# A gated attention and mixture-of-experts block: four blocks of 512 tokens, a first block in two halves, and a product kept in PSUM

### Which function is being tuned?

```python
# 1. x = x + tanh(g_xattn) * wkv(decay, first, layernorm(x), ctx), a recurrence along the steps:
ww = u + kt
q = jnp.maximum(pp, ww)
e1 = jnp.exp(pp - q)
e2 = jnp.exp(ww - q)
y_t = (e1 * aa + e2 * vt) / (e1 * bb + e2)
...
# 2. x = x + tanh(g_ffn) * moe(layernorm(x)), float32:
scores = jax.nn.softmax(logits.astype(jnp.float32), axis=-1)
topk_w, topk_idx = jax.lax.top_k(scores, K)
...
for e in range(E):
    g = h @ w_gate[e].T
    u = h @ w_up[e].T
    out = jax.nn.silu(g) * u @ w_down[e].T
    y = y + cw[:, e:e + 1].astype(x.dtype) * out
```

### What does the change do?

The tokens go in four blocks of 512. The first block is cut into two units of 256 tokens (`UNITS`): the first nine feature tiles run for the first unit, then the same nine for the second, then the other thirteen tiles for all 512 tokens (`STEPS_OF_0`), and `WORK` lists every step. The head runs on the first unit alone, channel half by channel half; the second unit's part of it runs between the first unit's nine tiles, and the slots of the next block begin after these. In the head, VectorE takes over the weighing of v, and GpSimd waits for stated points of VectorE's work before its own large operations. The product of silu and up goes to PSUM, over up, and back to SBUF with the second multiplication. In the later blocks ScalarE does the normalisations and copies the first step, quotients are taken two sequences at a time, and x has two buffers in place of a copy. The small constants come in one array. The hardware loop is gone: the blocks are written out. The core of the diff:

```diff
-MAIN = 384
 TOK = 512
-BLOCKS = (TOKENS - TOK) // MAIN + 1
+BLOCKS = TOKENS // TOK
...
-EARLY = 9
-EARLY_LN = 3
-DVE_SPLITS = (10, 11, 13, 14)
-EXP_SLOTS = (3, 18)
-RECIPS = 6
+EARLY = 4
+LEAD = 9
+RECIPS = 5
...
+UNITS = tuple((0, h * TOK // 2, TOK // 2) for h in range(2)) + tuple((b, 0, TOK) for b in range(1, BLOCKS))
+STEPS_OF_0 = ([(0, j, 0, TOK // 2) for j in range(LEAD)] + [(0, j, TOK // 2, TOK // 2) for j in range(LEAD)]
+              + [(0, j, 0, TOK) for j in range(LEAD, TILES)])
+WORK = STEPS_OF_0 + [(b, j, 0, TOK) for b in range(1, BLOCKS) for j in range(TILES)]
+FIRST = (0, LEAD) + tuple(len(STEPS_OF_0) + (b - 1) * TILES for b in range(1, BLOCKS))
+ENDS = tuple(len(STEPS_OF_0) + b * TILES for b in range(BLOCKS))
+SPREAD = {n: u for u in range(2) for n in range(FIRST[u], FIRST[u] + 4)}
+SPLITS = {4: 0, 5: 1, 6: 2, 7: 4, 8: 6, 9: 8, 10: 9, 11: 11, 12: 13, 13: 14, 14: 16, 15: 18, 16: 19, 17: 20, 18: 21,
+          19: 22, 20: 24, 21: 25}
+DVE_SPLITS = (10, 13, 15, 17, 19, 21)
+SPLIT_AT = {n: j for j, n in SPLITS.items()}
...
+def slot_of(n):
+    b = WORK[n][0]
+    if b + 1 == BLOCKS or n < LEAD:
+        return None, None
+    return b + 2, n - (LEAD if b == 0 else ENDS[b - 1])
...
-        x_x1 = sb("x_x1", [P, CC * TOK])
+        x_x1 = [sb(f"x_x1_{i}", [P, CC * TOK]) for i in range(2)]
...
+                by_h(n, ps_gate[:, n % 2, 0:w], 0).then_inc(gate_done.sem, 1)
+                if n >= 2:
+                    pe.wait_ge(act_ready.sem, n - 1)
+                by_h(n, ps_up[:, n % 2, 0:w], 1).then_inc(up_done.sem, 1)
...
+                if n == LEAD - 4:
+                    turn_x1(1)
+                if n == LEAD - 2:
+                    turn_h(1)
+                if n == LEAD - 1:
+                    logits(1)
+                if n == LEAD:
+                    turn_cw(1)
+                    spread_cw(LEAD)
+                    spread_cw(LEAD + 1)
...
+            def normalise(u, dst, src, mrs_done, norm_done):
+                act.wait_ge(mrs_done.sem, mrs_done.at(u))
+                for i in range(RUNS):
+                    nc.scalar.activation(dst[:, i, :], src[:, i, :], ACT.Identity, bias=minus_mrs[:, i:i + 1],
+                                         scale=rs[:, i:i + 1]).then_inc(norm_done.sem, 1)
...
+            pool.wait_ge(sum_a.sem, sum_a.at(0))
+            for c in range(CC):
+                head_weigh_new(0, c)
+            for c in range(CC):
+                head_numerator(0, c)
+            pool.wait_ge(sum_b.sem, sum_b.at(1, 1))
...
-                nc.vector.tensor_tensor(a, a, ps_up[:, j % 2, 0:width(b)], ALU.mult).then_inc(gu_ready.sem, 1)
+                if n in SPREAD:
+                    nc.vector.tensor_tensor(a, a, up, ALU.mult).then_inc(gu_ready.sem, 1)
+                    dve.wait_ge(gu_ready.sem, n + 1)
+                    u = SPREAD[n]
+                    dve.wait_ge(cw_spread.sem, 4 * u + (n - FIRST[u]) // 2 * 2 + 2)
+                    nc.vector.tensor_tensor(a, a, spread_of(n), ALU.mult).then_inc(act_ready.sem, 1)
...
+                    nc.vector.tensor_tensor(up, a, up, ALU.mult).then_inc(gu_ready.sem, 1)
+                    dve.wait_ge(gu_ready.sem, n + 1)
+                    dve.wait_ge(cw_in[n % 2].sem, cw_arrived(n))
+                    nc.vector.tensor_tensor(a, up, cw_b[:, n % 2, 0:w], ALU.mult).then_inc(act_ready.sem, 1)
...
+            def head_sums(u, c, sums_done):
+                nc.vector.tensor_tensor_scan(half(b_h, u, c), decay[:, c * TOK:c * TOK + UNITS[u][2]],
+                                             half(e1_h, u, c), 0.0, ALU.mult, ALU.add).then_inc(sums_done.sem, 1)
...
+            def head_denominator(u, c):
+                dve.wait_ge(sum_b.sem, sum_b.at(u, c + 1))
+                dve.wait_ge(e2_ready.sem, e2_ready.at(u, c + 1))
+                nc.vector.tensor_tensor(half_runs(den0, u, c)[:, :, 1:STEPS], half_runs(b_h, u, c)[:, :, 0:STEPS - 1],
+                                        half_runs(e2_den, u, c)[:, :, 1:STEPS], ALU.add).then_inc(den_ready.sem, 1)
+            def head_weigh(u, c):
+                dve.wait_ge(head_v_in[u].sem, 16)
+                dve.wait_ge(sum_b.sem, sum_b.at(u, c + 1))
+                nc.vector.tensor_tensor(half(e1_h, u, c), half(e1_h, u, c), half(v_a, u, c),
+                                        ALU.mult).then_inc(ev_ready.sem, 1)
+            def head_weighed_sums(u, c):
+                dve.wait_ge(ev_ready.sem, ev_ready.at(u, c + 1))
+                dve.wait_ge(den_ready.sem, den_ready.at(u, c + 1))
+                head_sums(u, c, sum_a)
+            def head_invert(u, c):
+                dve.wait_ge(den_ready.sem, den_ready.at(u, c + 1))
+                part = half_runs(den0, u, c)[:, :, 1:STEPS]
+                nc.vector.reciprocal(part, part).then_inc(rden_ready.sem, 1)
+            def head_x1(u, c):
+                num = half_runs(num_y, u, c)[:, :, 1:STEPS]
+                dve.wait_ge(rden_ready.sem, rden_ready.at(u, c + 1))
+                dve.wait_ge(num_ready.sem, num_ready.at(u, c + 1))
+                nc.vector.tensor_tensor(num, num, half_runs(den0, u, c)[:, :, 1:STEPS], ALU.mult).then_inc(y_ready.sem, 1)
+                dve.wait_ge(y_ready.sem, y_ready.at(u, c + 1))
+                dve.wait_ge(y0_ready.sem, y0_ready.at(u, c + 1))
+                dve.wait_ge(head_x_in[u].sem, 16)
+                nc.vector.scalar_tensor_tensor(half(x_of(0), u, c), half(num_y, u, c), g_tanh[:, 0:1],
+                                               half(x_of(0), u, c), ALU.mult, ALU.add).then_inc(x1_new.sem, 1)
+            def head_split_h(u, i, n):
+                t = (seq0(u) + i) * STEPS
+                dve.wait_ge(h_hi_ready.sem, h_hi_ready.at(u, i + n))
+                nc.vector.tensor_tensor(h_lo[:, :, t:t + n * STEPS].rearrange("p c (n t) -> p c n t", n=n),
+                                        ps_tok[:, lane(u, i):lane(u, i) + n, :].rearrange("p n (c t) -> p c n t", c=CC),
+                                        h_hi[:, :, t:t + n * STEPS].bitcast(F32).rearrange("p c (n t) -> p c n t", n=n),
...
+            for c in range(CC):
+                head_new_sums(0, c)
+            for c in range(CC):
+                head_denominator(0, c)
+            for c in range(CC):
+                head_weigh(0, c)
+            for c in range(CC):
+                head_weighed_sums(0, c)
+            for c in range(CC):
+                head_invert(0, c)
+            for c in range(CC):
+                head_x1(0, c)
+            head_new_sums(1, 0)
+            h_statistics(0)
+            normalise_h(0)
+            for i in range(runs_of(0)):
+                head_split_h(0, i, 1)
+            head_new_sums(1, 1)
+            head_denominator(1, 0)
+            differences(0)
+            head_denominator(1, 1)
+            route(0)
+            for c in range(CC):
+                head_weigh(1, c)
+            for n in range(len(WORK)):
+                tile(n)
+                if n == 0:
+                    for c in range(CC):
+                        head_weighed_sums(1, c)
+                if n in (1, 2):
+                    head_invert(1, n - 1)
+                if n == LEAD - 5:
+                    for c in range(CC):
+                        head_x1(1, c)
+                if n == LEAD - 4:
+                    h_statistics(1)
+                if n == LEAD - 3:
+                    normalise_h(1)
+                if n == LEAD - 2:
+                    head_split_h(1, 0, runs_of(1))
+                if n == LEAD - 1:
+                    differences(1)
+                    route(1)
+                u, slot = slot_of(n)
+                if u is not None:
+                    mix(u, slot)
```

More of the change, by code:

```diff
@@ L66, with __init__, at, seq0 @@
 class Signal:
[L69 to L101, removed]
+    def __init__(self, sem, counts):
+        self.sem, self.counts = sem, counts
+    def at(self, u, k=None):
+        return sum(self.counts[:u]) + (self.counts[u] if k is None else k)
+def seq0(u):
+    return UNITS[u][1] // STEPS
+def runs_of(u):
+    return UNITS[u][2] // STEPS
+def lane(u, i):
+    return 2 * i if u == 0 else i
+def bank_mates(u, i):
+    return i + 1 if u == 0 else min(runs_of(u), i // 2 * 2 + 2)
+def unit_of(n):
+    return FIRST.index(n) if n in FIRST else None
+def slot_of(n):
[3 more added lines that the diff above has]
+    return b + 2, n - (LEAD if b == 0 else ENDS[b - 1])
+def program(nc, x_tok, x_chan, v_chan, w_all, consts, out):
     cw_rows = nc.dram_tensor("cw_rows", (BLOCKS, EXPERTS, TOK), F32, kind="Internal").ap()
@@ L165, in flat @@
[L165 to L174, removed]
+        bn = sb("bn", [P, RUNS, 6])
+        mv = sb("mv", [P, RUNS, 2])
+        var_eps = sb("var_eps", [P, RUNS])
+        rs = sb("rs", [P, RUNS])
+        minus_mrs = sb("minus_mrs", [P, RUNS])
+        lmax = sb("lmax", [P, RUNS])
+        lsub = sb("lsub", [P, RUNS, EXPERTS])
@@ L223, in wait_w_lo, with cw_arrived @@
```

(264 more changed lines are left out.)

738 lines of the change are left out of this document (401 added, 337 removed).

### Where does the old version spend its time?

The page is one execution under the profiler, slowest core; times in us unless marked ns, Lnnn a source line. Parts: engine busy times, 40 slices in busy tenths (PEclk is TensorE's granted clock), DMA queues, the critical chain, the costliest instruction groups (busy, mean ns, idle before and its releaser), DMA issues. The chain is left out here.

```text
span 452.3 us, 6633 instructions
## 1 busy us (share of the span) xinstructions
PE 403.6 (89%) x2174; PEld 376.3 (83%) x2174; DVE 281.6 (62%) x540; ACT 176.3 (39%) x318; POOL 193.4 (43%) x158
## 2 busy tenths in 40 slices
PE   0117999879999999999999999899889999999996
PEld 0106998859999999999999999789889988888884
DVE  2987678795456698457499744669964543233333
ACT  1505566422545423362732354353224433332231
POOL 1679558963234633323532423373332333332232
PEclk9999999988999999999999999999989999999999
DMA  7127545411143322115232214422111232221221
GB/s 229 51 70 243 159 141 158 132 41 55 54 117 114 87 67 61 66 49 154 68 86 62 70 52 97 140 86 67 54 54 51 68 104 71 70 67 51 70 71 46
DMA packets 25466, 40.21 MB, mean 89 GB/s; under 512 B 4240, under 2 KB 18384, under 8 KB 25440
## 3 DMA queue, kind: packets, MB, share of 16 engines
q1 hardware_dynamic: 22000, 33.59, 24.8%
q10 hardware_dynamic: 3440, 6.29, 4.7%
HBM read 37.64 MB, written 2.23 MB: 88 GB/s over the span
## 5 line engine op out<-in xcount | busy, mean ns | idle before, releaser
L631 POOL TENSOR_TENSOR a_lo<-a,a_hi 128x384 fp32r<-128x384 f32 (+1 forms) x110 | 122.6, 1115 | 221.9 <-ACT a_hi L546 221.9
L844 DVE TENSOR_TENSOR a<-a,ps_up 128x384 f32<-128x384 f32 (+1 forms) x110 | 63.5, 577 | 126.7 <-PE ps_up L320 110.5
L546 ACT CAST a_hi<-a 128x384 fp32r<-128x384 f32 (+1 forms) x110 | 58.9, 536 | 201.9 <-DVE a L851 194.2
L315 PE MATMUL ps_gate<-h_hi,w_hi 128*128 128x384 f32 (+1 forms) x220 | 79.0, 359 | 0.2 <-ACT a L534 0.2
L315 PE MATMUL ps_up<-h_hi,w_hi 128*128 128x384 f32 (+1 forms) x220 | 77.2, 351 | 0.3 <-DVE a L844 0.3
L316 PE MATMUL ps_up<-h_hi,w_lo 128*128 128x384 f32 (+1 forms) x220 | 77.1, 350 | 0.0
L316 PE MATMUL ps_gate<-h_hi,w_lo 128*128 128x384 f32 (+1 forms) x220 | 77.0, 350 | 0.0
L315 PE MATMUL ps_y<-a_hi,w_hi 128*128 128x384 f32 (+1 forms) x220 | 76.5, 348 | 0.2 <-ACT a_hi L546 0.2
L316 PE MATMUL ps_y<-a_hi,w_lo 128*128 128x384 f32 (+1 forms) x220 | 76.3, 347 | 0.0
L851 DVE TENSOR_TENSOR a<-a,cw_b 128x384 f32<-128x384 f32 (+1 forms) x108 | 69.0, 639 | 11.7 <-DMA cw_b<-cw_rows 5.3
L534 ACT ACTIVATE a<-ps_gate 128x384 f32<-128x384 f32 (+1 forms) x110 | 56.1, 510 | 34.8 <-PE ps_gate L320 25.8
(11 more groups left out here) (80 smaller groups left out, 400.9 us busy)
## 6 DMA issues: line engine op xcount, KB each, us to landing
w_raw<-w_all SPq DMA_DIRECT2D x22, 384.0 KB, 3.2
cw_b<-cw_rows SPq DMA_DIRECT2D x35, 192.0 KB, 3.1
cw_b<-cw_rows SPq DMA_DIRECT2D x16, 168.0 KB, 2.8
cw_b<-cw_rows SPq DMA_DIRECT2D x16, 144.0 KB, 2.7
cw_b<-cw_rows SPq DMA_DIRECT2D x8, 256.0 KB, 3.2
cw_b<-cw_rows SPq DMA_DIRECT2D x20, 96.0 KB, 2.7
cw_b<-cw_rows SPq DMA_DIRECT2D x15, 120.0 KB, 2.4
xk<-x_tok ACTq DMA_DIRECT2D x4, 384.0 KB, 4.0
```

What stands on the lines that cost most here:

```text
L315: nc.tensor.matmul(dst, w[0], m_hi, start=start, stop=False)
L546: nc.scalar.copy(a_hi[:, j % 2, 0:width(b)], a32[:, j % 2, 0:width(b)]).then_inc(a_hi_ready.sem, 1)
L631: nc.gpsimd.tensor_tensor(a_lo[:, j % 2, 0:width(b)], a32[:, j % 2, 0:width(b)], a_hi[:, j % 2, 0:width(b)].bitcast(F32), ALU.subtract).th ...
L844: nc.vector.tensor_tensor(a, a, ps_up[:, j % 2, 0:width(b)], ALU.mult).then_inc(gu_ready.sem, 1)
```

### What were the times without the change?

| | before |
|---|---|
| time, median of three runs | 454.52 us |
| span of the profiled execution | 452.3 us |
| TensorE matmul busy (PE) | 403.6 us (89%), 2,174 matmuls |
| TensorE weight loads busy (PEld) | 376.3 us (83%) |
| VectorE busy (DVE) | 281.6 us (62%) |
| ScalarE busy (ACT) | 176.3 us (39%) |
| GpSimd busy (POOL) | 193.4 us (43%) |

### What was predicted before the run?

TensorE was taken to bound the kernel from the first tile at 38.8 us, the head (mostly VectorE's chain) before it. 454.5 + 1 - 9 - 7 + 3 = 442, with the copies gone 441 us, range 431 to 451.

### Faster or slower?

Faster: a run takes 2.5% less time than it did.

The changed kernel takes 444.88 us against 455.39 us (medians of four runs each): a ratio of 0.9753, with a 95% interval of 0.9711 to 0.9795. Its own four runs lie between 443.43 and 445.42 us. The profiled execution took 445.42 us, its span is 443.6 us.

A forecast was written before the change was run, and what follows sets the result against it.

The forecast's parts named there:

- wider blocks alone bring little: Clean tiles of all blocks: about 361 us before and 356 after, 5 us gained, which the half tiles give back.
- the gain lies in the head and the stalls: Before the first tile and in TensorE's waits: 9 us from an earlier start, 7 us from fewer stalls.
- The first tile starts near 30 us, 9 us earlier: Head: with 256 tokens instead of 384 and an undisturbed addition, start near 30 us instead of 38.8.
- leaving VectorE alone: Head: an addition that took 2.38 us beside GpSimd's work is left to itself, part of the 9 us.
- Wider blocks gain 5 us in the clean tiles: Matmuls of all blocks: about 4 x 68 + 89 = 361 us before, 4 x 89 = 356 after.
- one passage fewer, wider slots and less work on VectorE: TensorE's stalls after the head: these, with a little of the clock, should save 7 us.
- an idle stretch of 3.1 us: After the head: TensorE lacks 4.2 and 3.1 us in two stretches, counted among the stalls to be reduced.
- the waits for the new x: TensorE: 22.7 - 13.4 = 9.3 us of them put after the head, part of the stalls to save.
- The half tiles run at 0.13 us a matmul and lose 6 us: First block's 18 half tiles: 324 matmuls of 256 columns for 162 of 512, 42 for 36 us.
- Squeezing the second half's head between nine short tiles costs perhaps 3 us: First block: the second unit's head between the first unit's nine short tiles, perhaps 3 us lost.
- the strongest way to the slower side: First block: nine short tiles, about 20 us, don't hide the second unit's chain; 19 us exposed, about 460 us.
- the cost in the first block (3 + 6 us): First block: 3 us for the squeezed second head plus 6 us lost by the half tiles.

### Why the prediction's size was right by luck, and which steps failed

The change saved 10.5 us of 455.4 (444.88 us; the forecast was 441 us, 431 to 451). **The main cause is the block width.** The kernel before with four blocks of 512 tokens, and nothing else of the change, took 440.89 us, 14.5 us less than 455.39 (16.4 less than the 457.29 us timed beside it). The prediction had said that wider blocks alone bring little and that the gain lies in the head and the stalls. The rest of the change, as it was made, cost 4 us: it started the first tile 17.3 us earlier than those four blocks alone (26.26 against 43.53 us), but its first block's result came 6.3 us later (163.07 against 156.77).

Step by step:

- *The first tile starts near 30 us, 9 us earlier.* Right, and too cautious: it started at 26.26 us, 12.5 us earlier. The share that was put down to leaving VectorE alone is small: with GpSimd not held back the first tile started at 27.01 us, 0.75 us later. The first tile started at 38.80 us with 384 tokens and at 43.53 with 512 in the same head, so 128 tokens are 4.7 us, and 256 tokens would start near 34 us by that (an estimate). The other 8 us or so must then come from the rebuilt head; that was not tried by itself.
- *Wider blocks gain 5 us in the clean tiles, and one passage fewer, wider slots and less work on VectorE save 7 us of stalls.* The sign was right, the size too small: 12 us forecast, 16.3 measured. Between block results, 98.3 us per 512 tokens became 94.8 (7.0 us in two blocks), and the one block of 83.05 us among blocks of 73.72 vanished (9.3 us). That block prepared 512 tokens behind tiles of 384; its two equals prepared 384. That this mismatch of widths is its cause is argued from them and was not tried by itself. With four blocks of 512 and VectorE's work left as it was, no block stands out either (95.6 and 95.4 us), so the lighter VectorE is not needed for it. The prediction counted an idle stretch of 3.1 us in it as one among others, and took a share of it for the gain instead of the whole 9.3 us. It also misread the waits for the new x. It took the 22.7 us of the whole span less the longest wait of 13.4, and put 9.3 us behind the head; but three of the nine waits, 16.4 us, lie before the first tile, so 6.3 us are left (the line below the list).
- *The half tiles run at 0.13 us a matmul and lose 6 us.* Near in the pace, too dear in the loss: 0.12 us a matmul at the full clock (six between the starts at 75.45 and 76.17 us), and 0.227 us at 512 columns (twelve between 400.05 and 402.77 us), so 324 x 0.12 - 162 x 0.227 = 2 us are lost where the clock is full.
- *Squeezing the second half's head between nine short tiles costs perhaps 3 us.* This step failed by the most. What the prediction named as the strongest way to the slower side, 19 us of the second half's chain exposed, is near what came: 512 tokens at the old pace, started 12.5 us earlier, would have ended the first block at 143.2 us, and it ended at 163.07, some 20 us later. TensorE idled 17.6 us between 40 and 160 us. With GpSimd's and ScalarE's work for the second half put in another order, one weight split held back and nothing removed, the kernel took 436.55 us, and the first block ended 9.8 us earlier. So some 8.3 us of the time hung on the order: a numerator, an inverse deviation and ScalarE's copy stood in in-order queues behind work that could wait. The other half of the 20 us stays with that order too. The Trainium skill, "PSUM — Partial Sum Buffer", section "Engine vs sequencer instructions", says that the queues of ScalarE, VectorE and GpSimd are strictly first in, first out; the trace agrees, with the inverse deviation whose input was ready at 50.8 us and which began at 56.16, behind GpSimd's next low part and split.

The waits for the new x in the kernel before, from 38.7 us on (us in total, times, longest):

```profile
PE ps_mix L341 <- DVE x_x L768: 6.3, 6, 1.4
```

In sum, 12.5 + 16.3 - 19.9 = 8.9 us of the span were gained up to the last block's start. The early start was put 3.5 us too low, the wide blocks 4 us too low, and the cost in the first block (3 + 6 us) 11 us too low; that the forecast was within 4 us is luck, as these errors have opposite signs and nearly cancel.

The multiplication of 254 columns that took 2.02 us beside a GpSimd split of 1.98 us, and 0.42 us elsewhere in the same trace, was one cause of the 4.38 us wait. The Trainium skill, "SBUF — State Buffer", section "SBUF: two separate sides", says that VectorE with two inputs in SBUF and a GpSimd operation that reads SBUF take one port pair in turn, for a whole instruction each; the trace agrees on this pair of operations. In the head the change makes GpSimd wait, which guards against this; among the short tiles it did not.

Open: the part of the first block's loss that the new order leaves. In it, 4.1 us of waiting for the next block's x near 120 us stay in the changed kernel and with the mended order (four blocks alone: 4.3 us in three waits); it wasn't tried to remove them. Keeping the product of silu and up in PSUM was worth 2.5 us (447.35 us without it), all of it in the first block. With the product in SBUF the second multiplication took 2.09 and 2.30 us near 90 us, beside two GpSimd operations, against 0.42 and 0.43 us from PSUM, and TensorE waited 1.58 us for the first of them.

### What carries over to other kernels?

When work is hidden behind the tiles of the block before, look at the block whose successor is wider: here the one that prepared 512 tokens behind tiles of 384 took 9.3 us more than its equals, and four blocks of 512 alone carried the whole gain. An earlier start is worth only what the next stage can keep; read the first result as well as the first tile. When a chain is moved between tiles, go through each in-order queue and put what the chain needs ahead of what can wait; that was worth 8.3 us here.

### What did the runs show of the hardware that was not expected?

A wait of 4.38 us was followed by matmuls at half pace (0.21 to 0.22 us apart at 256 columns, granted clock 0.79 and 0.87 in the two stretches), so it cost more than its length; after the wait of 2.70 us the next half tile ran at 0.12 us a matmul. The length of the wait alone does not tell which it will be. With GpSimd not held back, that second wait took 2.73 us and matmuls 0.21 to 0.22 us apart followed from 59.8 to 66 us; with the product in SBUF it took 2.92 us and they followed from 58.5 to 61.5 us. In the kernel before, two waits of 1.44 and 1.22 us shortly after one another were followed by matmuls of 384 columns 0.32 us apart, against 0.17 elsewhere, and the granted clock from 330 to 335 us reads 0.66.

A multiplication on VectorE with both inputs in SBUF took as long as the GpSimd operation beside it left to run: 2.09 us, to 91.7 us, with GpSimd's ending at 91.4. With one input in PSUM it took 0.42 us beside the same GpSimd operation.

At the first tile, from 26.6 us, the matmuls also came 0.21 us apart, while the granted clock in the windows from 25 us reads 1.00: after a long idle stretch the pace is read from the starts of the matmuls, not from that column alone.
